# A graph layer with sixteen experts: the table of tiles is made beside the last scatters, the last tile of an expert is moved back, rows carry their place, results are scattered, and the combine reads them without gathers

## What was changed

The route stage goes away as a block of its own.

- **Table.** `make_plan`, a chain of 22 dependent steps at the end of DVE's update stage, makes `owner` and `start` from the fill counts; tiles lie across partitions, and three products on PE turn the result into rows (`plan`) and into `new` and `spare`, by which each tile knows which of its rows are new.
- **Last tile moved back.** An expert's last tile begins 128 rows before its last row instead of running past it, so no zero rows are written. Rows that the tile before has done already, and those of tiles without work, go to spare rows of `outs`. An expert with fewer than 128 rows reads what a store in the node stage put there: one DMA of 16 x 128 blank rows.
- **Rows carry their place.** A row is 264 numbers instead of 256: ACT writes `z` twice, POOL writes beside it the row's place in `outs` (choice, node). DVE turns it into an index, and POOL scatters the result there by indirect DMA instead of storing tiles in order.
- **Bias and residual.** DVE adds `b2` of the tile's expert to the loaded rows, and `take` adds the rows to the product, so that both results of a node hold `z` and their bias. `b2` is loaded spread over the partitions. The softmax weights are made at the start of the expert stage.
- **Weights.** SP loads one expert at a time, two on their way at once; the expert stage asks for the first.
- **Tile loads.** The rows of a tile are now needed until `take`. ACT loads tile t+3 after `y_ready` of tile t-1, no longer tile t+4 after the relu of t.
- **Combine.** Eleven ordered reads from each of two queues (SP and ACT) replace the gathers; ACT weighs the first result, and DVE does the rest in six instructions for a tile. PE and POOL have no part in it. The loop is written out for all 25 tiles.

```diff
+                nc.gpsimd.memset(blank[:, :, :], 0.0).then_inc(blank_made, 1)
...
+                sp.dma_start(bass.AP(tensor=d["rows"].tensor, offset=d["rows"].offset, ap=[[WR, P], [CAP * WR, NE], [1, WR]]), blank[:, :, :]).then_inc(blank_stored, 16)
...
-                    sp.dma_start(d["z"][f * P:f * P + r, :], z[b][0:r, :]).then_inc(stored[b], 16)
...
-                    nc.scalar.activation(z[b][0:r, :], xr[b][0:r, :], ACT.Identity, bias=shift2[p][0:r, :], scale=rstd2[p][0:r, :]).then_inc(s["z_ready"], 1)
+                    nc.scalar.activation(z[b][0:r, :, 0:D], xr[b][0:r, :].unsqueeze(1).to_broadcast([r, 2, D]), ACT.Identity, bias=shift2[p][0:r, :], scale=rstd2[p][0:r, :]).then_inc(s["z_ready"], 1)
...
+                def make_plan():
+                    link = Chain(dve, s["plan_step"], 0, 22)
+                    link(nc.vector.scalar_tensor_tensor(tiles[:, :], fill_f[:, :], float(P - 1), first_row[:, :], ALU.add, ALU.subtract))
...
+                    link(nc.vector.tensor_copy(c["plan"][:, :, :], ps_plan))
...
+                    nc.gpsimd.iota(z[b][:, :, D:D + 1], pattern=[[NT * P, 2], [1, 1]], base=e * P, channel_multiplier=1,
+                                   allow_small_or_imprecise_dtypes=True).then_inc(s["ids_made"], 1)
...
-def route_phase(nc, m, c, a, d, w):
...
+                load_expert(sp, a, w, 0)
+                sp.dma_start(b1[:, :, :], a["eb1"].rearrange("f (e k) -> f e k", e=NE)).then_inc(w_in[0], 16)
+                load_expert(sp, a, w, 1)
+                for e in range(NE):
+                    sp.wait_ge(w_in[e % AHEAD], 48 * (e // AHEAD + 1) + (16 if e % AHEAD == 0 else 0))
+                    sp.sem_inc(weights_ready, 1)
+                    if e + 2 < NE:
+                        load_expert(sp, a, w, e + 2)
...
-                    if not isinstance(i, int) or i + 1 < MT // DEEP:
-                        load(t + DEEP, p)
+                    if known(t, 1) and known_before(t, MT - DEEP + 1):
+                        act.wait_ge(y_ready, t)
+                        load(t + DEEP - 1, (p - 1) % DEEP)
...
-                    nc.vector.tensor_copy(y[p][:, :], ps_y[p][:, :]).then_inc(y_ready, 1)
+                    nc.vector.tensor_tensor(to_row[p][:, :], z[p][:, D:D + 1], c["spare"][:, bass.ds(t, 1)], ALU.add)
+                    nc.vector.tensor_tensor(y[p][:, :], ps_y[p][:, :], z[p][:, 0:D], ALU.add).then_inc(y_ready, 1)
...
+                    nc.vector.tensor_tensor(z[p][:, 0:D].unsqueeze(1), z[p][:, 0:D].unsqueeze(1), b2[:, bass.ds(e, 1), :], ALU.add)
...
-                    pool.dma_start(d["outs"][bass.ds(t * P, P), :], y[p][:, :]).then_inc(y_out[p], 16)
+                    nc.gpsimd.indirect_dma_start(
+                        out=d["outs"][:, :], out_offset=bass.IndirectOffsetOnAxis(ap=to_row[p][:, :].bitcast(U32), axis=0),
+                        in_=y[p][:, :], in_offset=None).then_inc(y_out[p], 16)
...
+PARTS = [(0, 1), (1, 2), (2, 4)] + [(t, min(t + 3, NT - 1)) for t in range(4, NT - 1, 3)] + [(NT - 1, NT)]
...
+                for i, (t0, t1) in enumerate(PARTS):
+                    r = rows_of(t0)
+                    act.dma_start(o[0:r, 1, t0:t1, :], by_tile[0:r, 1, t0:t1, :]).then_inc(o_in[i], 16)
```

More of the change, by code:

```diff
@@ L47 @@
 DEEP = 4
-SET = 2
 CAP = N + P
 BLOCKS = (NT + 1) // 2
-assert MT % DEEP == 0 and NE % SET == 0
+assert MT % DEEP == 0
+WR = D + 8
+DUMP = 2 * NT * P
+AHEAD = 4
 SCALE = float(HD) ** 0.25
@@ L1077, in update_phase @@
         row = [l.sb(f"row{b}", [P, 2], I32) for b in range(KEEP)]
+        chosen = l.sb("chosen", [P, KEEP, 2, NE])
+        fill_f = l.sb("fill_f", [P, NE])
+        first_row = l.sb("first_row", [P, NE])
+        tile_no = l.sb("tile_no", [P, 1])
+        tile_at = l.sb("tile_at", [P, 1])
+        upto = l.sb("upto", [P, NE, NE])
+        run_up = l.sb("run_up", [P, NE, NE])
+        tiles = l.sb("tiles", [P, NE])
+        tiles_i = l.sb("tiles_i", [P, NE], I32)
+        ends = l.sb("ends", [P, NE])
+        begins = l.sb("begins", [P, NE])
+        last_row = l.sb("last_row", [P, NE])
+        over = l.sb("over", [P, NE])
+        want = l.sb("want", [P, NE])
+        plan = l.sb("plan", [P, 3])
+        spare_at = l.sb("spare_at", [P, MT])
         ps_a = [l.ps(f"ps_a{p}", [P, 512]) for p in range(2)]
@@ L1415, in _ @@
                     count(f)
+                pe.wait_ge(s["planned"], 1)
+                for k in range(2):
+                    last = nc.tensor.matmul(ps_plan[:, k, :], plan[:, k:k + 1], c["ident"][:, 0:MT], start=True, stop=True)
+                last.then_inc(s["plan_turned"], 1)
+                pe.wait_ge(s["planned"], 2)
+                nc.tensor.matmul(ps_again, plan[:, 2:3].to_broadcast([P, P]), c["ident"][:, 0:MT], start=True, stop=True).then_inc(s["plan_turned"], 1)
             @block.scalar
@@ L1914, in expert_phase @@
         y = [l.sb(f"y{p}", [P, D]) for p in range(DEEP)]
+        to_row = [l.sb(f"to_row{p}", [P, 1], I32) for p in range(DEEP)]
+        gap = l.sb("gap", [P, NT])
         ps_t = [l.ps(f"ps_t{p}", [P, 2, P]) for p in range(2)] * 2
@@ L2087, in combine_phase @@
[L2087 to L2095 removed]
+        o = l.sb("o", [P, 2, NT, D])
+        stats = l.sb("stats", [P, NT, 6])
+        mv = l.sb("mv", [P, NT, 2])
@@ L2096, in combine_phase @@
+        rstd = l.sb("rstd", [P, NT])
+        xr, mix = c["xr_all"], c["mix_w"]
+        gamma_in = l.sem("gamma_in")
+        o_in = [l.sem(f"o_in{i}") for i in range(len(PARTS))]
+        weighed = l.sem("weighed")
         summed = l.sem("summed")
-        step = l.sem("step")
+        stats_ready = l.sem("stats_ready")
         var_ready = l.sem("var_ready")
         std_ready = l.sem("std_ready")
-        scale_ready = l.sem("scale_ready")
-        normed = l.sem("normed")
-        scaled = l.sem("scaled")
+        inv_ready = l.sem("inv_ready")
@@ L2285, in gps_layer_kernel @@
             "passes": m.sb("passes", [1, 1], I32),
-            "chosen": m.sb("chosen", [P, 2, NT, NE]),
             "gate_v": m.sb("gate_v", [P, NT, 2]),
             "mix_w": m.sb("mix_w", [P, 2, NT]),
-            "slots": m.sb("slots", [P, 2, NT], I32),
-            "fill": m.sb("fill", [P, NE]),
-            "owner": m.sb("owner", [1, MT], I32),
-            "start": m.sb("start", [1, MT], I32),
+            "plan": m.sb("plan", [1, 2, MT], I32),
+            "new": m.sb("new", [P, MT]),
+            "spare": m.sb("spare", [P, MT]),
             "base_moved": m.sem("base_moved"),
```

507 lines of the change are left out of this document (170 added, 337 removed).

## The computation

```python
z = layernorm(x)                                   # 3125 x 256
logits = z @ gate_w + gate_b                       # 16 experts
topk_vals, topk_idx = top_k(logits, 2); topk_w = softmax(topk_vals)
h = relu(z @ w1[e] + b1[e]); out_e = h @ w2[e] + b2[e]
y = z + sum_k topk_w[k] * out_{topk_idx[k]}
x = x + layernorm(y) * gamma + beta                # beta is folded into the kept x
```

## Where the time went without the edit

| What | Value |
|---|---|
| median of three runs | 1657.86 us |
| the profiled execution | 1654.84 us, of which the span of instructions is 1653.2 us |
| busy share of the span | PE 89%, DVE 64%, ACT 42%, POOL 41% |
| update stage ends, route stage begins | 1271.69 us, 1280.43 us |
| expert stage, combine stage begin | 1306.10 us, 1564.05 us |

### Profiler output for the unedited kernel

How to read it: one execution, slowest core, us unless ns; L and a number is a source line. 1 busy time by engine, 2 the same in 40 slices (tenths; PEclk the granted TensorE clock), 3 DMA queues, 4 the chain that set the end, 5 groups by cost and what they waited for, 6 DMA issues and landing times. The chain is left out here.

```text
span 1653.2 us, 28789 instructions
## 1 busy us (share of the span) xinstructions
PE 1473.4 (89%) x8270; PEld 886.2 (54%) x8271; DVE 1054.1 (64%) x2148; ACT 696.0 (42%) x1471; POOL 672.7 (41%) x698
## 2 busy tenths in 40 slices
PE   4999998799999999999969999999983299999686
PEld 3344443233333333333358788887862299999532
DVE  4777776366666666666658888888853544444266
ACT  0555555244444444444435555546531033333232
POOL 3333333677777777777600111010102312222275
PEclk9999998799999999999989999999996599999855
DMA  3233332888888888888687677676711586222244
GB/s 86 83 96 89 95 97 67 276 298 258 262 265 266 266 255 260 266 265 257 194 184 188 171 185 177 181 191 171 180 49 45 196 276 220 71 70 70 64 146 143
DMA packets 164107, 288.34 MB, mean 174 GB/s; under 512 B 34608, under 2 KB 109605, under 8 KB 164022
## 3 DMA queue, kind: packets, MB, share of 16 engines
q1 hardware_dynamic: 112166, 146.79, 31.7%
q0 software_dynamic: 42640, 132.14, 25.3%
q10 hardware_dynamic: 9216, 8.39, 1.7%
HBM read 241.52 MB, written 45.69 MB: 174 GB/s over the span
## 5 line engine op out<-in xcount | busy, mean ns | idle before, releaser
L842 POOL DMA_INDIRECT e_hid<-proj_kept,n_src x416 | 395.3, 950 | 142.0 <-issue 136.2
L857 PE MATMUL e_ps_h<-n_w1b,e_attr 128*128 128x512 f32 x832 | 394.0, 614 | 23.3 <-DVE e_hid L939 11.8
L939 DVE TENSOR_TENSOR e_hid<-e_ps_h,e_hid 128x1024 f32<-128x1024 f32 x207 | 252.4, 1224 | 153.2 <-PE e_ps_h L857 98.0
L971 ACT ACTIVATE e_hid<-e_hid 128x1024 f32<-128x1024 f32 x207 | 218.7, 1056 | 295.1 <-DVE e_hid L939 293.6
L857 PEld LDWEIGHTS e_ps_h<-n_w1b,e_attr 128*128 128x128 f32 x832 | 149.6, 191 | 270.3 <-issue 174.3
L1744 POOL DMA_INDIRECT rows_kept<-u_z,u_row x50 | 52.2, 1043 | 385.3 <-DVE u_row L1658 363.4
L2012 ACT ACTIVATE m_hT<-m_ps_h,w_b 128x128 f32<-128x128 f32 x256 | 73.1, 368 | 198.1 <-PE m_ps_h L1973 198.0
L2059 POOL DMA_DIRECT2D outs_kept<-m_y x64 | 49.6, 776 | 204.0 <-DVE m_y L2026 204.0
L1543 DVE TENSOR_TENSOR u_head_b<-u_head_a,u_head_b 128x2048 f32<-128x2048 f32 (+1 forms) x52 | 112.2, 2162 | 30.7 <-ACT u_head_b L1434 29.8
L1973 PEld LDWEIGHTS m_ps_h<-m_zT,m_w_tile 128*128 128x128 f32 x1024 | 125.8, 194 | 4.9 <-DVE m_zT L2040 1.7
L1973 PE MATMUL m_ps_h<-m_zT,m_w_tile 128*128 128x128 f32 x1024 | 126.4, 277 | 1.0 <-DVE m_zT L2040 1.0
(11 more groups left out here) (300 smaller groups left out, 2117.1 us busy)
## 6 DMA issues: line engine op xcount, KB each, us to landing
e_attr<-in_attrT SPq DMA_DIRECT2D x34, 768.0 KB, 6.1
u_head_b<-qT_kept SPq DMA_DIRECT2D x96, 256.0 KB, 5.1
w_w<-in_ew SPq DMA_DIRECT2D x32, 512.0 KB, 5.7
u_head_a<-qT_kept SPq DMA_DIRECT2D x96, 128.0 KB, 3.0
m_z<-rows_kept ACTq DMA_DIRECT2D x64, 128.0 KB, 2.1
outs_kept<-m_y POOLq DMA_DIRECT2D x64, 128.0 KB, 2.2
e_hid<-proj_kept,n_src POOLq DMA_INDIRECT x416, 4.1
proj_kept<-a_proj SPq DMA_DIRECT2D x24, 256.0 KB, 2.0
```

What stands on the lines that cost most here:

```text
L842: nc.gpsimd.indirect_dma_start(out=hid[slot][0:r, lane, :], out_offset=None, in_=d["proj"][:, :], in_offset=bass.IndirectOffsetOnAxis(ap=c ...
L857: last = nc.tensor.matmul(ps_h[j][0:r, lane % 2, :], attr[p][:, at:at + r], w1b[:, :], start=True, stop=True)
L939: last = nc.vector.tensor_tensor(hid[slot][:, 2 * j:2 * j + 2, :], ps_h[j][:, :, :], hid[slot][:, 2 * j:2 * j + 2, :], ALU.add)
L971: last = nc.scalar.activation(hid[slot][:, 2 * j:2 * j + 2, :], hid[slot][:, 2 * j:2 * j + 2, :], ACT.Relu)
```

## A guess before measuring

PE was taken to bound expert tiles (3.73 each), POOL's gathers the combine stage, DVE mostly the route stage. Terms -25.7 + 0.5 + 1.2 + 8 + 1.8 - 24.8 = -39.0 gave 1618 us, range 1606 to 1640.

## Timing with the edit

New time over old: 0.978, so faster.

The changed kernel takes 1618.65 us in the median of four executions (1615.28 to 1624.54); the kernel before, on the same chip, 1656.51 (1652.59 to 1659.51). The ratio is 0.978 (95% interval 0.976 to 0.980). The profiled execution took 1615.28, with a span of 1612.3. The total is what was forecast, its terms are not.

| | before | forecast | profiled after |
|---|---|---|---|
| expert stage starts at | 1306.10 | 1280.9 | 1277.16 |
| expert stage | 257.95 | 269.0 | 275.1 |
| combine stage, to the end of the span | 89.15 | 64.3 | 60.0 |

What follows compares the result with a forecast made beforehand.

Steps and rivals of the forecast that it cites:

- part 1: Route stage: it goes, -25.7; the plan's chain is hidden under the last scatter's landing; POOL's place writes add +0.5.
- part 2: Start of the expert stage: first `up` at 9.1 after waiting for weights, +1.2, bounds 0 and +4.2.
- part 3: Expert tiles: row loads asked for behind `take` land late while weights load; 11 tiles, +8, bounds 0 and +12.
- two periods cannot be shorter than 3.4 + L: Expert tiles: limit from late row loads, L being their landing; with L = 5.5 a tile takes 4.45.
- the 2.15 from `turn` to `take`: Expert tiles: time on PE from `turn` to the start of DVE's result copy, a term in the two-period limit.
- part 4: End of the expert stage: a scatter lands in 4.4 (2.4 to 6.7), a store in 2.2; +1.8, bounds +0.4 and +4.7.
- part 5: Combine stage: 89.2 becomes 64.3, -24.8, with a head of 8.6 and 2.1 for each tile on DVE.
- my bound of 11: Combine stage: the longest head allowed for, in the upper bound of 70 for the stage.
- That loads are not late: Rival, expert tiles: row loads land in time, part 3 falls to 0, time 1611; chance 0.24.
- DVE is not the bound: Rival judged: DVE becomes the expert stage's bound, a tile takes some 4.2, 64 tiles +29, time 1640; chance 0.15.
- TensorE at 1.2 GHz: Rival, expert tiles: PE's new waits keep its clock low, a tile about 3.1 more, up to 150 slower; chance 0.05.

Runs made afterwards that it cites:

- c3: Changed kernel with 60 more small dependent DVE steps ahead of the plan; 1629.93 us in one execution.
- a2: Changed kernel with all of ACT's combine-stage reads moved to POOL's queue, in 8 pieces; 1614.90 us, ratio 0.974.
- a3: Changed kernel with the update stage's 25 stores of `z` put back on SP's queue; 1620.08 us, ratio 0.9765.
- b5: Changed kernel with ACT issuing only the first two of its eleven combine-stage reads, POOL the rest in five pieces; 1616.42 us, ratio 0.975.
- a1: Changed kernel with DVE writing rows plus bias into another buffer, so ACT asks for tile t+4 again; 1602.95 us, ratio 0.966.
- b3: Changed kernel with PE reading a tile's owner from the table ahead of the next tile's `turn`; 1618.18 us, ratio 0.9745.
- a4: Changed kernel with one expert's weights on their way instead of two; 1619.0 us, ratio 0.977.
- b1: Changed kernel with 38 unused matmuls on the identity around the experts' first `turn`; 1619.99 us, ratio 0.977.
- c1: Changed kernel with a separate rows-plus-bias buffer, two combine reads on ACT, the rest on POOL, larger pieces held back, gamma loaded earlier; 1597.17 us, ratio 0.964.

## Review

### Why the prediction was right, and where it was wrong

The number was right (1618 forecast, 1618.65 measured), but its own steps were not all so, and that it was met so closely is luck.

- **The route stage (part 1)** went as forecast. The profiled start, 1277.16, lies 3.7 before the forecast, which the other executions put down to chance; they hold 1280.9 in their middle. The plan is covered, and better than I thought (c3).
- **The start of the experts (part 2)** is right for the first `up` (8.8 forecast as 9.1 after the start, +1.0 for +1.2). The step stopped there: in this execution the clock stays low through the second `up`, which costs another 2.4 up to the third. With the same code a2, a3 and c3 need 8.2 to 8.6 from the first `up` to the third, b5 needs 10.8, and the kernel before 8.1: the loss comes and goes between executions, and what decides it stays open.
- **The tiles (part 3)** is the step that failed, in size: +8 forecast, 13.1 in this execution, 16 to 22 in the four others with this code. Mechanism and landing are as forecast (5.4 for 5.5, over at 1358), and a1 shows that the load's place in the order is to blame. What I left out is what stands behind a `turn` on PE: the read of the table, 6.0 in all (b3, a4), and, in other executions, the clock, some 5 in b1. The mis-sized term of "two periods cannot be shorter than 3.4 + L" is the 2.15 from `turn` to `take`: it came from a tile in which the read is hidden. Behind the late turn of 1303.13 DVE's first step of `take` starts at 1306.02, which is 2.89. With that and a landing of 5.4 the same formula gives an estimate of 4.75 for a tile, where 4.84 was measured and 4.45 forecast.
- **The end of the experts (part 4)**: +0.6, from the last `take` to the combine stage, for +1.8. The scatters near the end land in 2.4 to 3.1, near my lower bound.
- **The combine stage (part 5)** has two misses that leave -4.3. The head is 12.7, beyond even my bound of 11: it is the block of ACT's issues, as I said, but eleven pieces held it for 12.0 where I took 7.8. The pace is 1.76 for 2.1: I added durations, which come to 2.2 in the trace, but the instructions of two tiles alternate on DVE, and by the trace each starts 0.03 to 0.09 before the one ahead of it has ended (1575.69 behind one that runs from 1575.30 to 1575.78); 25 tiles make 44 and not 52.5.
- **The rivals.** That loads are not late fell: they are, and what I drew from the rule of the Trainium skill ("DMA: Bandwidth & Descriptors", section "Queues, rings and completion order", turns packet by packet) does not hold here, since the landing depends on how much the other queue holds (5.4 beside two experts, 3.9 beside one, 2.1 alone). DVE is not the bound: late in the stage it still waits 1.0 before `take`, at a period of 3.73. TensorE at 1.2 GHz did not come as a state, but in the first tiles and in a few behind waits for rows.

So in the profiled execution the tiles cost 5.1 more than forecast and the start 2.1, the end 1.2 less and the combine stage 4.3 less, and the expert stage started 3.7 early: together some 2 less, a span of 1612.3 for 1614. In the other profiles with this code the early start is missing and the tiles cost 8 to 14 more than forecast; the terms of the changed kernel's three other executions are not shown.

### What to carry to other kernels

When a buffer is held for longer, write down the new chain from its release to the next use, and then, on the engine that waits, everything that was hidden behind the point where it now stops. A result that some engine writes anyway can go into a buffer of its own and free the first one early (a1: 16 us). Ahead of an engine's own work no long list of transfers should stand on its queue.

### What the runs showed that I had not expected

- The same expert stage took 275.1 to 281.2 in five profiles: behind some of PE's waits for rows, of 1.0 to 2.7, the granted clock of a window of 10 us is down to 0.72 (c3; 0.67 in b1), and which tiles this meets changes from run to run.
- A read of gamma, spread over the partitions, was what the first sum waited for last (b5); with its load moved away and the larger pieces held back the first sum came 3.1 after the start (c1).
- The first piece of a read through POOL's queue needed longer: 5.0 in a2, where SP's of the same size took 2.0, and 5.6 in c1, where SP's of the same size took 2.9.
